# Two attention layers: products for the maxima alternate with value products, and the first group's work moves between VectorE and GpSimd

**Profiler page.** How to read it: one execution, slowest core, us unless ns; L and a number is a source line. 1 busy time by engine, 2 the same in 40 slices (tenths; PEclk the granted TensorE clock), 3 DMA queues, 4 the chain that set the end, 5 groups by cost and what they waited for, 6 DMA issues and landing times. The chain is left out here.

```text
span 1662.8 us, 22758 instructions
## 1 busy us (share of the span) xinstructions
PE 1268.8 (76%) x7830; PEld 1116.1 (67%) x7830; DVE 897.1 (54%) x1963; ACT 512.5 (31%) x873; POOL 748.6 (45%) x744
## 2 busy tenths in 40 slices
PE   3799999653788888899378889767815998888840
PEld 2587778652677787888257777767715987888740
DVE  5544542647556666643555554277597433333338
ACT  4322333200233333343433333244300433333310
POOL 4632422401446655666562320142301777777740
PEclk9878999655789999999689999976759999999975
DMA  5322221601234333324532323123200333323339
GB/s 166 80 53 61 55 64 26 203 1 51 64 76 89 83 83 77 85 45 54 163 81 63 67 60 70 28 90 114 77 0 22 92 100 98 97 89 96 93 107 316
DMA packets 104557, 138.78 MB, mean 83 GB/s; under 512 B 17025, under 2 KB 76843, under 8 KB 104382
## 3 DMA queue, kind: packets, MB, share of 16 engines
q1 hardware_dynamic: 76030, 87.47, 19.3%
q0 software_dynamic: 24192, 45.65, 12.0%
q10 hardware_dynamic: 4224, 4.19, 0.7%
HBM read 68.83 MB, written 41.42 MB: 66 GB/s over the span
## 5 line engine op out<-in xcount | busy, mean ns | idle before, releaser
L2008 POOL DMA_INDIRECT e_xg<-xn_scratch,e_gather_id x124 | 121.3, 978 | 108.0 <-SPq L159 70.5
L445 ACT ACTIVATE a_prob<-bank 128x512 f32<-128x512 f32 (+1 forms) x160 | 94.8, 599 | 202.0 <-PE bank L302 144.2
L2024 POOL DMA_INDIRECT plane_scratch<-e_y,e_scatter_id x124 | 125.0, 1008 | 42.7 <-issue 36.9
L335 PEld LDWEIGHTS bank<-a_vp,a_prob 128*128 128x128 f32 x1024 | 138.0, 203 | 1.5
L539 DVE TENSOR_REDUCE a_nmax<-bank 128x4 f32<-128x308 f32 x256 | 111.5, 474 | 49.1 <-PE bank L276 48.4
L335 PE MATMUL bank<-a_vp,a_prob 128*128 128x34 f32 (+1 forms) x1024 | 135.2, 278 | 0.0
L1372 POOL DMA_INDIRECT acc_scratch<-e_y,e_ids x64 | 101.1, 1580 | 30.1 <-issue 20.0
L276 PE MATMUL bank<-a_kblk,a_q_hi 128*128 128x308 f32 x256 | 87.3, 372 | 35.4 <-DVE a_nmax L539 32.9
L148 POOL TENSOR_TENSOR a_rstd<-a_rstd,neg_half 128x4 f32<-128x4 f32 x16 | 16.6, 1035 | 213.8 <-DVE a_rstd L143 213.8
L97 PE MATMUL bank<-e_xs_hi,e_w_hi 128*128 128x512 f32 x256 | 110.3, 431 | 1.4 <-DVE e_xs_lo L1300 1.4
L98 PE MATMUL bank<-e_xs_hi,e_w_lo 128*128 128x512 f32 x256 | 105.5, 412 | 0.0
(11 more groups left out here) (305 smaller groups left out, 3687.1 us busy)
## 6 DMA issues: line engine op xcount, KB each, us to landing
a_qaug<-a_q_hi SPq DMA_DIRECT2D x256, 64.0 KB, 2.0
e_stage<-in_L_ffn_w SPq DMA_DIRECT2D x24, 512.0 KB, 3.8
e_yc<-plane_scratch SPq DMA_DIRECT2D x24, 512.0 KB, 8.3
a_qaug<-a_q_lo SPq DMA_DIRECT2D x128, 64.0 KB, 2.0
xn_scratch<-e_xn SPq DMA_DIRECT2D x16, 512.0 KB, 3.3
e_stage<-in_L_ffn_eW SPq DMA_DIRECT2D x30, 256.0 KB, 4.0
x_sb<-in_x SPq DMA_DIRECT2D x8, 512.0 KB, 8.1
a_qaug<-a_nmaxT SPq DMA_DIRECT2D x32, 128.0 KB, 3.7
```

Of the source, the lines that this page charges most:

```text
L335: e.matmul(o[:, 2 * VW * r:2 * VW * (r + wide)], prob[:, (g * NCK + half * 5 + r) % RING, ts], vp[:, b, half, VAT[r]:VAT[r] + wide, :, :]. ...
L445: e.activation(prob[r, k % RING, :], bank[4 + k % 2][r, :], ACT.Exp, scale=float(DH) ** -0.5).then_inc(*a_prob.inc(L, k))
L2008: e.indirect_dma_start(out=xg[i % 4][:, j, :], out_offset=None, in_=xn_d, in_offset=bass.IndirectOffsetOnAxis(ap=gather_id[:, a:a + 1], ax ...
L2024: e.indirect_dma_start(out=plane_d, out_offset=bass.IndirectOffsetOnAxis(ap=scatter_id[:, a:a + 1], axis=0), in_=y_sb[s % 3][:, j, :], in_ ...
```

**Starting point.**

| | us |
|---|---|
| median of 3 runs | 1680.34 |
| lowest and highest | 1671.6, 1683.51 |
| profiled execution, its own time | 1664.58 |
| its span | 1662.8 |
| TensorE busy in the span | 1268.8 (76%) |
| VectorE busy | 897.1 (54%) |
| GpSimd busy | 748.6 (45%) |
| ScalarE busy | 512.5 (31%) |
| mean granted TensorE clock | 0.858 |

**Computes.**

```python
# layer 0; layer 1 is the same without biases
qh = (layernorm(x) @ Wq + bq)   # 16 heads of 16
kh = (ctx @ Wk + bk)            # 77 keys for each of 4 batches
vh = (ctx @ Wv + bv)
attn = softmax(qh @ kh.T / 4)
x = x + (attn @ vh) @ Wo + bo
x = x + ffn(layernorm(x))       # experts, then the second layer
```

**Modification.** In the loop each of the 16 products for the maxima is now followed by two or three value products of the group before, with one of the first six scores at every third; the turning of the maxima and the remaining scores, turnings, queries and output products follow after the loop. VectorE's reductions and normalisations follow the same order. `values(g, i)` now makes one product instead of ten. For the first group of each layer, VectorE normalises the tokens (with a signal of its own, `ln_first`) and GpSimd makes the eight copies of the high keys (`kaug[0:32]`); `k_lo` lies in the space of `oT_lo`, and ScalarE does the first group's turned tokens and queries between the copies of the low keys and of the ones. The blank values are set earlier on GpSimd.

```diff
-            k_lo = xT_lo[:].rearrange("p c n -> p (c n)")[:, 0:DC * BATCH * KV].rearrange("p (c n) -> p c n", c=DC)
+            k_lo = oT_lo[:].rearrange("p c n -> p (c n)")[:, 0:DC * BATCH * KV].rearrange("p (c n) -> p c n", c=DC)
...
-                    e.wait_ge(*ln_out[q_ln](g, GT - 1))
+                    e.wait_ge(*(ln_out[q_ln](g, GT - 1) if g else ln_first(q_ln, GT - 1)))
...
-                def values(g, j):
+                def values(g, i):
+
+                    j, half, r = i // NCK, i % NCK // 5, i % 5
                     w, b, ts = bank[6 + j % 2], g // GB, slice(j * P, (j + 1) * P)
-                    if j >= 2:
-                        e.wait_ge(*a_on(L, g, j - 2))
-                    elif g > 0:
-                        e.wait_ge(*a_y(L, g - 1, j))
-                    if j == 0:
+                    if i % NCK == 0:
+                        if j >= 2:
+                            e.wait_ge(*a_on(L, g, j - 2))
+                        elif g > 0:
+                            e.wait_ge(*a_y(L, g - 1, j))
+                    if i == 0:
                         e.wait_ge(*a_prob(L, g * NCK + NCK - 1))
                         if g == 0:
                             e.wait_ge(*a_vp(L, BATCH - 1, 4))
-                    for half in range(DC):
-                        o = w[:, half * 8 * VW:(half + 1) * 8 * VW]
-                        for r in range(4):
-                            wide = 4 if r == 0 else 1
-                            e.matmul(o[:, 2 * VW * r:2 * VW * (r + wide)],
-                                     prob[:, (g * NCK + half * 5 + r) % RING, ts],
-                                     vp[:, b, half, VAT[r]:VAT[r] + wide, :, :].rearrange("p r i n -> p (r i n)"),
-                                     start=(r == 0), stop=False)
-                        m = e.matmul(o, prob[0:WIDTH[3], (g * NCK + half * 5 + 4) % RING, ts],
+                    o = w[:, half * 8 * VW:(half + 1) * 8 * VW]
+                    x = prob[:, (g * NCK + half * 5 + r) % RING, ts]
+                    if r < 4:
+                        wide = 4 if r == 0 else 1
+                        e.matmul(o[:, 2 * VW * r:2 * VW * (r + wide)], x,
+                                 vp[:, b, half, VAT[r]:VAT[r] + wide, :, :].rearrange("p r i n -> p (r i n)"),
+                                 start=(r == 0), stop=False)
+                    else:
+                        m = e.matmul(o, x[0:WIDTH[3], :],
                                      vl[0:WIDTH[3], b, half, :, :, :].rearrange("p r i n -> p (r i n)"), start=False,
                                      stop=True)
-                    m.then_inc(*a_pv_p.inc(L, g, j))
+                        if half == DC - 1:
+                            m.then_inc(*a_pv_p.inc(L, g, j))
 
...
-                    for s in range(NCK):
-                        if g < NG:
-                            score(g, s)
+                    for i in range(4 * GT):
+                        if i % 3 == 0 and g < NG:
+                            score(g, i // 3)
                         if g + 1 < NG:
-                            for i in ((0, 1, 2, 3), (4, 5), (6, 7, 8, 9), (10, 11), (12, 13, 14, 15))[min(s, 4)] * (s < 5):
-                                top(g + 1, i)
-                            if s == 5:
-                                top_turn(g + 1)
-                        if s in (1, 3, 5, 6):
-                            j = (1, 3, 5, 6).index(s)
-                            if g > 0:
-                                values(g - 1, j)
-                            else:
-                                make_values(j)
-                        if s == 6 and g + 2 < NG:
-                            for c in range(DC):
-                                turn(g + 2, c)
-                        if s == 7 and g > 0:
-                            for c in range(DC):
-                                out_turn(g - 1, c)
-                        if s == 8 and g + 2 < NG:
-                            for m_ in range(DC):
-                                query(g + 2, m_)
-                        if s == 9 and g > 0:
-                            for half in range(2):
-                                back(g - 1, half)
+                            top(g + 1, i)
+                        if g > 0:
+                            for k in range(i * NCK * GT // (4 * GT), (i + 1) * NCK * GT // (4 * GT)):
+                                values(g - 1, k)
+                        elif i % 4 == 3:
+                            make_values(i // 4)
+                    if g + 1 < NG:
+                        top_turn(g + 1)
+                    if g < NG:
+                        score(g, 6)
+                    if g + 2 < NG:
+                        for c in range(DC):
+                            turn(g + 2, c)
+                    if g < NG:
+                        score(g, 7)
+                    if g > 0:
+                        for c in range(DC):
+                            out_turn(g - 1, c)
+                    if g < NG:
+                        score(g, 8)
+                    if g + 2 < NG:
+                        for m_ in range(DC):
+                            query(g + 2, m_)
+                    if g < NG:
+                        score(g, 9)
+                    if g > 0:
+                        for half in range(2):
+                            back(g - 1, half)
...
-                for b in range(BATCH):
+                def one_hot(b):
                     e.activation(kaug[96:96 + H, :, b, :, :],
                                  ident[96:96 + H, 96:96 + H].rearrange("p (r i o) -> p r i o", i=2, o=1).broadcast_to(
                                      [H, NPAIR, 2, KV]), ACT.Copy).then_inc(*a_kaug_one.inc(L, b))
+
+                def key_low(m_, r):
+                    q = slice(32 * r, 32 * r + 32)
+                    for i in range(2):
+                        e.activation(kaug[32:64, m_ * 4 + r, :, i, :],
+                                     f(k_lo[q, m_, :]).rearrange("p (b s) -> p b s", b=BATCH), ACT.Copy,
+                                     scale=pair[q, i:i + 1]).then_inc(*a_kaug_lo.inc(L, m_, r, i))
+
+                one_hot(0)
+                one_hot(1)
+                for c in range(DC):
+                    turned(0, c)
                 e.wait_ge(*a_k_lo(L, DC - 1))
                 if L == 0:
                     e.wait_ge(*a_pair())
+                key_low(0, 0)
+                key_low(0, 1)
+                for m_ in range(DC):
+                    query(0, m_)
                 for m_ in range(DC):
                     for r in range(4):
-                        q = slice(32 * r, 32 * r + 32)
-                        for i in range(2):
-                            e.activation(kaug[32:64, m_ * 4 + r, :, i, :],
-                                         f(k_lo[q, m_, :]).rearrange("p (b s) -> p b s", b=BATCH), ACT.Copy,
-                                         scale=pair[q, i:i + 1]).then_inc(*a_kaug_lo.inc(L, m_, r, i))
-                for g in range(2):
-                    for c in range(DC):
-                        turned(g, c)
-                    for m_ in range(DC):
-                        query(g, m_)
+                        if (m_, r) not in ((0, 0), (0, 1)):
+                            key_low(m_, r)
+                one_hot(2)
+                one_hot(3)
+                for c in range(DC):
+                    turned(1, c)
+                for m_ in range(DC):
+                    query(1, m_)
 
...
-                    if g == 0 and c == 0:
-                        e.wait_ge(*a_kaug_lo(L, DC - 1, 3, 1))
                     e.tensor_tensor(xT_lo[:, c, :], bank[c][:, :], f(xT_hi[:, c, :]), ALU.subtract).then_inc(
                         *a_xT_lo.inc(L, g, c))
 
...
 
                 def out_turned(g, c):
                     e.wait_ge(*a_oT_hi(L, g, c))
+                    if g == 0 and c == 0:
+                        e.wait_ge(*a_kaug_lo(L, DC - 1, 3, 1))
                     e.tensor_tensor(oT_lo[:, c, :], bank[2 + c][:, :], f(oT_hi[:, c, :]), ALU.subtract).then_inc(
                         *a_oT_lo.inc(L, g, c))
 
                 def norm(g, part):
                     if part == 0:
                         e.wait_ge(*x_io[g]("load" if L == 0 else "reload"))
-                        if g >= 2:
+                        if g >= 3:
                             e.wait_ge(*ln_out[q_ln](g - 2, GT - 1))
                     ln_sums(e, q_ln, g, ln, range(2 * part, 2 * part + 2))
                     if part == 1:
...
                 if not biased:
                     e.memset(qb[:], 0.0).then_inc(*a_nobias.inc("qb"))
                     e.memset(bvb[:], 0.0).then_inc(*a_nobias.inc("bvb"))
-                for part in range(2):
-                    norm(0, part)
                 if L == 0:
                     e.wait_ge(*a_mask("rest_to"))
                     e.tensor_reduce(pair[:], head[:].rearrange("p (a i) -> p i a", i=2), AX_X, ALU.add).then_inc(
```

(117 more changed lines are left out.)

**Outcome.** The kernel now needs 3.5% less time.

The changed kernel takes 1606.66 us (median of 10 runs, 1599.68 to 1610.29) against 1672.24 us (median of 10, 1649.32 to 1683.51) for the kernel before: a ratio of 0.9648 with a 95% interval of 0.9601 to 0.9694, or 3.5% faster. The ratio leaves out the slow runs, those over 1.5% above the fastest of their kernel, and by it about 59 us came off, while the medians of all are 65.6 us apart. The prediction was 1643 us, 1615 to 1667.

A forecast was written before the change was run, and what follows sets the result against it. The prediction took TensorE to set the pace, waiting for VectorE's reductions in the maxima's bursts. Its terms, 21 + 9 + 4 + 3 = 37 us off, gave 1643 us, range 1615 to 1667 us.

The forecast's parts named there:

- TensorE waits for VectorE's reductions: Steady part of both attention layers: maximum products wait on shared banks for 474 ns reductions, 32.9 us over the kernel.
- 21 us for the loop: Value products behind every maximum product take 21 us off the 32.9; tops of groups 0 and 1 keep some 10.
- The start of the layers: Before each layer's first score: queries start about 11 and 8 us earlier; slower copies return part, leaving 9 and 4 us.
- 3 us for value building: Value building that waited for GpSimd gains 3 us more.
- For the clock: Dips to 0.6 to 0.8 around 80 to 120 and 150 to 180 us could vanish or others come: 15 us either way.
- The way to a slower kernel: Late maxima's row delays first scores, 2 us in 14 groups; 15 us of clock, GpSimd slowed: 1700 us; slower by over 1% 0.04.

**Why the prediction was right in its direction and wrong in its size.**

The main cause of the outcome is the loop. In the kernel before, TensorE made the 16 products for the maxima of a group in bursts of two and four over two banks, so that it ran at the pace of VectorE's reductions (474 ns each). Set alternately with value products, they hide the reductions. The loop's period, the time for one group of 512 tokens, fell at the full clock from 29.15 to 24.84 us, in both layers. The new loop put alone into the kernel before took 1622.55 us, ratio 0.9687; the first group's new order put alone took 1679.37 us, ratio 1.0036; both together have 0.9648. The first group's order is worth more beside the new loop than these ratios tell: in the profiles it took another 17.3 us off ahead of the layers' first outputs, but 15.3 us went back at the layers' ends, most of it by a fall of the clock.

1. That TensorE waits for VectorE's reductions, and that value products between would hide them, was forecast rightly. It is no matter of the clock, since the granted clock was 1.00 in both periods. With the maxima taken over half of the keys, which cut the reductions to 311 ns and left TensorE's work as it was, the old loop's period fell by 1.45 us and the kernel to 1632.83 us (ratio 0.9735). The same cut in the changed kernel left the period at 24.8 us.

2. The step that failed is the size of this term: 21 us for the loop, where the profiles show 53. The prediction took the 21 us from the idle time that the page shows ahead of the maxima's products (32.9 us, less what would stay). That idle time did fall by 17.7 us. But the period fell by 4.3 us, while its idle time ahead of these products had been 2.0 us. Five periods in each layer gave 148.97 to 119.34 us (with one dip of the clock in the former) and 141.51 to 119.29 us. Twice the undisturbed 22.2 is 44 us, and one more loop of 4.3 us in each layer stands ahead of them: 53 us, two and a half times the forecast. A part of the stall was counted as busy. The same 170 instructions of a period were busy for 25.68 us before and 23.44 after at the same clock, and a burst of four took 1.89 us from its start to the next product, at 0.14 to 0.23 us of work for each, with 0.85 us called idle.

3. The start of the layers was overrated. The forecast was 9 and 4 us before the first score; measured were 6.0 and 0.1 us. The first queries did start 9.6 us earlier in the first layer, near the 11 forecast, but only 3.3 in the second, not 8. There VectorE took 6.47 us to normalise the four tiles while GpSimd set blanks and made key copies; GpSimd had taken 8.09 us for it. The first maxima's 16 products then took about 12 us instead of about 10.4, with the statistics of the third group now among VectorE's reductions, and the second group's queries ran wholly at the half clock, 5.3 instead of 4.4 and 4.6 us. The prediction added 3 us for value building that no longer waits for GpSimd. Against the kernel before that was too high, as from the first score to the first output the undisturbed second layer gained 5.2 us, of which a loop with the new period is 4.3, and about 1 us in each layer is left. Yet the new loop needs this part: put in alone, it made TensorE stand for 4.5 and 5.2 us in the two layers while VectorE waited for GpSimd's values, and in the changed kernel that wait is gone.

4. For the clock the prediction allowed up to 15 us either way. It went both ways at once, and that the two nearly cancelled is luck. In the profiles two stretches of the half clock (1.2 of 2.4 GHz) in the middle of the first layer, which cost the kernel before 9.5 and 7.5 us, are gone, and the last group's loop, 18.08 us before, takes 25.86 and 30.14 us. In five profiles with the new loop no layer has such a dip in its middle. The old loop had one or more in two of three profiles.

5. The way to a slower kernel named in the prediction, that the maxima's copy now comes too late for the next group's first score, came true once in each layer, in the last group, and not in 14: 1.27 and 1.88 us of waiting. What follows costs more than the wait. After it the granted clock falls to half in both layers, in each of three profiles of kernels with this wait and the first group's new order. With the maxima's copies of the last group issued ahead of 12 others, the wait and the dip are gone, the loop takes 17.9 us, and the kernel 1587.87 us against 1609.74 on the same chip. So some 20 us of the gain were given back at the end of the layers, and without that the forecast would have missed by more. The 1700 us named for this way do not add up: 14 waits of 2 us and 15 us of clock against 37 us are 1686 us, and the 14 us between were given to GpSimd without a row.

Why the clock falls after the late copy there, and not in the kernel with the new loop alone, which waits as long (1.3 and 1.65 us, clock 1.00), stays open. So does why the loop of the changed kernel keeps the clock up in the middle of the layers: that it does is seen in five profiles of five, but the old loop with shorter reductions had no dip either, and no run tested a mechanism.

**What to carry to other kernels.**

Price a stall of TensorE by starts: take the distance from the first product of a burst to the next other product, subtract the same count at the unstalled spacing, and use the idle column only as a lower bound; here it showed 2.0 of 4.3 us. Where few banks couple a fast producer to a slower consumer, put other TensorE work between the products: here it took 4.3 us off the period, and reductions shorter by a third took 1.45. Look also at what else stands in the consumer's order, as one late input of VectorE cost TensorE 4.5 to 5.2 us once in each layer. When a loop gets shorter, look at the loops with less work in them, above all the last: a copy chain that fitted before came 1.3 to 1.9 us late there, and with the clock that followed it gave back 20 us. Price a part of a change beside the other parts as well as alone; one that gained nothing alone can be what lets another work.

**What the runs showed of the hardware.**

In three profiles a wait of 1.27 to 2.3 us of TensorE ahead of the last group's first score was followed by 1.2 GHz for 13.7 to 23.9 us in the records, though TensorE was busy all the time, and so cost 6 to 10 us beyond itself; with the maxima's copies issued first it was gone. Waits of 1.27 and 1.65 us in the same place, in the kernel with the new loop alone, were followed by the full clock. VectorE's normalisation, four instructions of 128x256, took 4.19 us in the first layer beside GpSimd's key copies and 6.47 us in the second beside its blanks and key copies. Two key blocks of 128x616 took 2.85 us beside the key copies, where the kernel before took 1.50 without them:

```profile
765.92 6.47 DVE L156 TENSOR_SCALAR a_xn<-x_sb,a_mv,a_rstd 128x256 f32<-128x256 f32 x4 [0.95 <-POOL a_rstd L149]
...
775.69 2.85 DVE L637 TENSOR_TENSOR a_kblk<-a_k_hi,head 128x616 fp32r<-128x616 f32 x2
...
768.44 11.16 POOL L763 TENSOR_TENSOR a_kaug<-a_k_hi,pair 32x616 fp32r<-32x616 f32 x8
```

The rows overlap in time. The Trainium skill says in "SBUF — State Buffer", section Who interferes with whom, that VectorE and GpSimd share one pair of SBUF ports as an exclusive lock. The longer durations agree with that; no run here took GpSimd's work away to show how long they would be alone.
